# Linear attention's level rounds cut in halves within a new order of the engines, and the keys and values of the next attention projected earlier

## The diff under test

TensorE: a projection's two accumulating matmuls (`c` 0 and 1) become two entries of the order, and each `y` and `z` becomes two parts of 32 matmuls (`u` 0 to 7 and 8 to 15), between which other work may be put; the waits and signals stay with the first and last part, and the operations on VectorE stay whole. The order of a step is new on all four engines, with the strings `SLOTS` and `EVENTS` to match. `gnorm_w` no longer multiplies the gates (a GpSimd operation on 128x1536 in each unit) but the rows of `Wo`, once for each pair of units. The cross attention's key projection is issued behind the last matmul of the feed-forward, on banks 0 to 3, with all eight evictions on ScalarE (two ahead of the square root of the layer norm, six behind it); its values are projected behind the transposes of the normalised result, ahead of the queries. `x4_km` and `x4_vx` lie behind the feed-forward's buffers.

The diff, without the new strings, the new orders of ScalarE and VectorE, and the matching renames of waits:

```diff
-                def project(name, blk):
-                    if name == "pk0":
+                def project(name, blk, c):
+                    if c == 0 and name == "pk0":
                         pe.wait_ge(g3_w, 16 * (i // 2 + 1))
-                    p = take(pe, name, i)
-                    for c in range(DC):
-                        ins = pe.matmul(p[:, :], g3_kqv[:, c, blk * P:(blk + 1) * P],
-                                        h_T[:, c, i % 2 * 512:(i % 2 + 1) * 512]
-                                        .rearrange("p (c b t) -> p b c t", c=NC, b=NB), start=(c == 0), stop=(c == DC - 1))
-                    ins.then_inc(G[name], 1)
+                    p = bank_of(name, i) if c else take(pe, name, i)
+                    ins = pe.matmul(p[:, :], g3_kqv[:, c, blk * P:(blk + 1) * P],
+                                    h_T[:, c, i % 2 * 512:(i % 2 + 1) * 512]
+                                    .rearrange("p (c b t) -> p b c t", c=NC, b=NB), start=(c == 0), stop=(c == DC - 1))
+                    if c == DC - 1:
+                        ins.then_inc(G[name], 1)
...
-                def level_y(n):
-                    if n:
+                def level_y(n, part):
+                    if part:
+                        pass
+                    elif n:
...
-                    for u in range(U):
+                    for u in range(U // 2 * part, U // 2 * part + U // 2):
...
-                    ins.then_inc(G[f"y{n}"], 1)
-
-                def level_z(n):
-                    after(pe, f"m{n}", j)
-                    for u in range(U):
+                    if part:
+                        ins.then_inc(G[f"y{n}"], 1)
+
+                def level_z(n, part):
+                    if part == 0:
+                        after(pe, f"m{n}", j)
+                    for u in range(U // 2 * part, U // 2 * part + U // 2):
                         for q in range(4):
                             r = slice(BLK * q, BLK * q + BLK)
                             ins = pe.matmul(bank[1][r, u * 16:(u + 1) * 16], W_c[r, u, :], Yc[r, u, :],
                                             start=True, stop=True)
-                    ins.then_inc(G[f"z{n}"], 1)
+                    if part:
+                        ins.then_inc(G[f"z{n}"], 1)
...
@@ -1306,6 +1313,8 @@
 
                 def from_state(c):
                     after(pe, f"Sa{c - 1}" if c > 1 else "S0", j)
+                    if c > 1:
+                        after(pe, f"Q{c - 1}", j)
...
                 def outputs(x):
-                    pe.wait_ge(g3_wout, 16 * (k // 2 + 1))
+                    pe.wait_ge(g3_woscaled, k // 2 + 1)
...
                 if front:
-                    project("pk0", 0)
-                if back:
-                    level_y(0)
-                if front:
-                    project("pk1", 1)
-                if back:
-                    level_z(0)
-                if front:
                     exponents(1)
                 if back:
+                    level_y(0, 0)
+                    level_y(0, 1)
+                if front:
+                    project("pk0", 0, 0)
+                    exponents(0)
+                if back:
+                    level_z(0, 0)
+                    level_z(0, 1)
+                    gates(0)
+                if front:
+                    project("pk0", 0, 1)
+                if back:
+                    level_y(1, 0)
+                if front:
+                    project("pk1", 1, 0)
+                if back:
+                    level_y(1, 1)
                     tok_v(3)
+                if front:
+                    project("pk1", 1, 1)
+                if back:
+                    level_z(1, 0)
+                    tok_v(1)
+                    level_z(1, 1)
+                if front:
+                    project("pq1", 3, 0)
+                    project("pq1", 3, 1)
+                if back:
+                    level_y(2, 0)
                     tok_v(0)
-                    level_y(1)
-                if front:
-                    exponents(0)
-                if back:
-                    level_z(1)
-                if front:
-                    project("pq0", 2)
-                if back:
-                    level_y(2)
-                    tok_v(1)
-                    tok_v(2)
-                    level_z(2)
-                if front:
-                    project("pv0", 4)
-                if back:
-                    level_y(3)
+                    level_y(2, 1)
                 if outp:
                     outputs_T(0)
-                if back:
-                    level_z(3)
-                if front:
-                    project("pv1", 5)
+                if front:
+                    project("pv1", 5, 0)
+                if back:
+                    level_z(2, 0)
+                    tok_v(2)
+                    level_z(2, 1)
+                if front:
+                    project("pq0", 2, 0)
+                    project("pv1", 5, 1)
+                if back:
+                    level_y(3, 0)
+                    level_y(3, 1)
+                if front:
+                    project("pq0", 2, 1)
+                    project("pv0", 4, 0)
+                if back:
+                    level_z(3, 0)
+                    level_z(3, 1)
+                if front:
+                    project("pv0", 4, 1)
                 if back:
                     last_y()
                 if front:
-                    project("pq1", 3)
+                    tok_kq("tkk0", 0, 0)
+                    project("pv2", 6, 0)
                 if back:
                     last_z()
-                    gates(0)
-                if front:
-                    tok_kq("tkk0", 0, 0)
+                if front:
+                    project("pv2", 6, 1)
+                    tok_kq("tkk1", 1, 0)
                 if back:
                     deltas(0)
-                if front:
-                    tok_kq("tkk1", 1, 0)
+                    gates(2)
+                if outp:
+                    outputs_T(1)
+                if back:
+                    outer(0)
+                if outp:
+                    outputs_T(2)
+                if back:
+                    inner(0)
+                    from_state(1)
+                    gates(1)
                 if outp:
                     outputs_T(3)
                 if back:
-                    outer(0)
-                    gates(1)
-                    from_state(1)
-                if front:
-                    project("pv2", 6)
-                if back:
+                    gates(3)
                     deltas(1)
                 if front:
-                    tok_kq("tkq1", 1, 1)
-                if back:
-                    inner(0)
+                    products(1)
+                if back:
                     outer(1)
-                    gates(3)
+                    inner(1)
+                    from_state(2)
                 if outp:
-                    outputs_T(1)
-                if back:
-                    from_state(2)
+                    outputs(1)
+                if back:
+                    deltas(2)
+                if front:
+                    products(0)
+                if back:
+                    outer(2)
                 if front:
                     tok_kq("tkq0", 0, 1)
-                    products(1)
-                if back:
-                    deltas(2)
-                if outp:
-                    outputs_T(2)
-                if back:
-                    inner(1)
-                    outer(2)
-                if front:
-                    products(0)
                 if back:
                     inner(2)
-                    gates(2)
                     from_state(3)
                 if outp:
-                    outputs(1)
+                    outputs(0)
                 if back:
                     deltas(3)
-                if outp:
-                    outputs(0)
+                if front:
+                    tok_kq("tkq1", 1, 1)
                 if back:
                     inner(3)
...
                 def gated():
                     after(pool, "X3", k)
-                    after(pool, "gtw", k)
-                    after(pool, "oT2", k - 1)
+                    after(pool, "gs3", k)
+                    after(pool, "oT3", k - 1)
...
-                def weigh_gates():
-                    after(pool, "gs2", j)
-                    pool.tensor_tensor(gt[:, :, :], gt[:, :, :], g3_gn[:, :].unsqueeze(1).to_broadcast([P, U, DV]),
-                                       ALU.mult).then_inc(G["gtw"], 1)
+                def weigh_outputs():
+                    pool.wait_ge(g3_wout, 16 * (k // 2 + 1))
+                    for m in range(VC):
+                        ins = pool.tensor_tensor(g3_wo[:, m, :], g3_wo[:, m, :], g3_gn[:, m:m + 1].to_broadcast([P, D]), ALU.mult)
+                    ins.then_inc(g3_woscaled, 1)
...
                 if outp:
                     gated()
```

(194 more changed lines are left out.)

77 lines of the change are left out of this document (33 added, 44 removed), and 24 rows, old and new, of tables (EVENTS, SLOTS).

## The program it belongs to

```
def _L1_attn_ref(x, ...):            # 32 heads, DK 48, DV 96, 4 sequences of 256 tokens, D 256
    h = rmsnorm(x, rms1_w)
    q = short_conv(h @ Wq, conv_q_w); k = short_conv(h @ Wk, conv_k_w); v = short_conv(h @ Wv, conv_v_w)
    q, k = (l2norm(q), l2norm(k))
    g = -jnp.exp(A_log) * jax.nn.softplus(h @ Wa + dt_bias)
    beta = jax.nn.sigmoid(h @ Wb)
    o = gated_delta_rule(q, k, v, g, beta)      # S = S*exp(g); delta = (v - k S)*beta; S += k delta; o = q S
    gate = (h @ Wg).reshape(b, t, H, DV)
    o = rmsnorm(o, gnorm_w) * jax.nn.silu(gate)
    h2 = x + o.reshape(b, t, VD) @ Wo
    ff = rmsnorm(h2, rms2_w)
    return h2 + jax.nn.silu(ff @ W1) * (ff @ W3) @ W2

def _L1_xattn_ref(q, latent_kv, Wq, Wkv_expand, Wout):   # 16 heads
    qp = q @ Wq.T
    k, v = jnp.split(latent_kv @ Wkv_expand.T, 2, axis=-1)
    ...                                          # causal softmax attention, then @ Wout.T

x = _layernorm(x + _L1_attn_ref(x, ...))
x = _layernorm(x + _L1_xattn_ref(x, ctx_512, ...))
```

## The kernel as it stood

| | |
|---|---|
| median of 3 runs | 1925.43 us (1924.67 to 1927.84) |
| the profiled execution's own time | 1929.84 us |
| its span in the trace | 1928.1 us |
| mean granted TensorE clock | 0.885 of full speed |
| TensorE matmul busy | 1643.7 us (85%) |
| VectorE busy | 1173.1 us (61%) |
| ScalarE busy | 749.9 us (39%) |
| GpSimd busy | 504.7 us (26%) |
| chain that ended last | TensorE 77%, issue 10%, VectorE 8% |

### Profiler output for the unedited kernel

How to read it: one execution, slowest core, us unless ns; L and a number is a source line. 1 busy time by engine, 2 the same in 40 slices (tenths; PEclk the granted TensorE clock), 3 DMA queues, 4 the chain that set the end, 5 groups by cost and what they waited for, 6 DMA issues and landing times.

```text
span 1928.1 us, 65747 instructions
## 1 busy us (share of the span) xinstructions
PE 1643.7 (85%) x29468; PEld 1070.0 (55%) x29468; DVE 1173.1 (61%) x2245; ACT 749.9 (39%) x1386; POOL 504.7 (26%) x428
## 2 busy tenths in 40 slices
PE   7999959679799889889899989998987788988864
PEld 5666535435466566566556656655656535555432
DVE  4787654456666677567667667766765322432486
ACT  2354522443444435335434444443541231233264
POOL 4001100032343245135234234414423120100043
PEclk9899979788898899789889789978897889899896
DMA  3000001200000000000000000000000030000000
GB/s 87 1 2 2 1 25 40 88 1 22 4 11 22 12 11 30 3 12 30 4 12 30 3 12 30 11 6 28 11 3 12 1 105 0 1 1 1 1 0 22
DMA packets 24431, 33.62 MB, mean 17 GB/s; under 512 B 3955, under 2 KB 20323, under 8 KB 24163
## 3 DMA queue, kind: packets, MB, share of 16 engines
q1 hardware_dynamic: 24163, 29.54, 5.1%
HBM read 27.44 MB, written 1.05 MB: 15 GB/s over the span
## 4 chain that ended last, share of the span: by engine, by line
PE 77%; issue 10%; DVE 8%; ACT 2%; POOL 1%; DMA 0%; POOLq 0%; DVEq 0%; SPq 0%; ACTq 0%
PE ps L1204 14%; PE ps L1236 5%; PE ps L1345 5%; PE ps L1365 5%; PE ps L1225 5%; PE ps L871 3%; PE ps L423 3%; PE ps L1276 3%; PE ps L1303 3%; PE ps L1470 2%; PE ps L435 2%; PE ps L1314 2%; DVE arena L1934 2%; PE ps L1212 2%; PE ps L388 2%
## 5 line engine op out<-in xcount | busy, mean ns | idle before, releaser
L1833 DVE SCALAR_TENSOR_TENSOR arena<-arena,g_cw 128x512 f32<-128x512 f32 x336 | 314.3, 964 | 19.9 <-ACT arena L1514 18.0
L1204 PE MATMUL ps<-x_T,g_kqv 128*128 128x512 f32 x448 | 290.1, 783 | 4.5 <-DVE arena L1961 2.6
L1513 ACT ACTIVATE arena<-ps 128x512 f32<-128x512 f32 x112 | 66.6, 594 | 295.0 <-PE ps L1204 295.0
L1236 PE MATMUL ps<-arena 32*32 32x16 f32 x8192 | 104.7, 189 | 64.6 <-issue 61.0
L1236 PEld LDWEIGHTS ps<-arena 32*32 32x32 f32 x8192 | 92.7, 117 | 101.1 <-issue 81.4
L1204 PEld LDWEIGHTS ps<-x_T,g_kqv 128*128 128x128 f32 x448 | 96.3, 237 | 91.0 <-issue 84.9
L1225 PEld LDWEIGHTS ps<-arena 32*32 32x32 f32 x8192 | 85.1, 114 | 80.7 <-issue 55.4
L1225 PE MATMUL ps<-arena 32*32 32x16 f32 x8192 | 93.5, 186 | 26.2 <-issue 17.3
L1766 POOL TENSOR_TENSOR arena<-arena,minus_pairs 32x512 f32<-32x512 f32 x64 | 82.0, 1281 | 79.0 <-PE ps L1345 73.3
L1901 DVE TENSOR_TENSOR arena<-arena,ps 128x256 f32<-128x256 f32 x64 | 27.0, 422 | 124.0 <-PE ps L1236 124.0
L1345 PE MATMUL ps<-g_wg,x_T 128*128 128x384 f32 x256 | 101.1, 518 | 0.0
(11 more groups left out here) (340 smaller groups left out, 3429.3 us busy)
## 6 DMA issues: line engine op xcount, KB each, us to landing
g_kqv<-in_g_kqv SPq DMA_DIRECT2D x8, 896.0 KB, 4.7
g_wg<-in_g_wg SPq DMA_DIRECT2D x8, 384.0 KB, 3.0
g_wo<-in_g_wo SPq DMA_DIRECT2D x8, 384.0 KB, 3.1
m_wi<-in_m_wi SPq DMA_DIRECT2D x16, 128.0 KB, 2.2
arena<-in_f_w SPq DMA_DIRECT2D x2, 704.0 KB, 5.0
arena<-in_m_wgT SPq DMA_DIRECT2D x8, 176.0 KB
arena<-in_m_wuT SPq DMA_DIRECT2D x8, 176.0 KB
arena<-in_m_wdT SPq DMA_DIRECT2D x8, 176.0 KB
```

Source lines behind the costliest of these rows:

```text
L1204: ins = pe.matmul(p[:, :], g3_kqv[:, c, blk * P:(blk + 1) * P], h_T[:, c, i % 2 * 512:(i % 2 + 1) * 512] .rearrange("p (c b t) -> p b c t" ...
L1236: ins = pe.matmul(bank[1][r, u * 16:(u + 1) * 16], W_c[r, u, :], Yc[r, u, :], start=True, stop=True)
L1513: act.activation(x[:, m, :, PAD:], p, ACT.Copy)
L1833: dve.scalar_tensor_tensor(y[:, m, :, :], x[:, m, :, tap:tap + S], g3_cw[:, i // 2, w + m, tap:tap + 1], y[:, m, :, :], ALU.mult, ALU.add) ...
```

## On the chip

The kernel now needs 5.6% less time.

The changed kernel takes 1818.35 us (1815.16 to 1826.31) against 1926.63 us (1924.67 to 1930.76) for the kernel before: a ratio of 0.944, with a 95% interval of 0.941 to 0.948. That is 108 us less, and it lies outside the range I gave. The profiled execution took 1819.80 us, with a span of 1818.1 us and a mean granted clock of 0.931 (before: 0.885).

The account below looks back on a forecast made before the run. It took TensorE's own order to set the loop's pace, with matmuls filling about nine tenths of a 69.1 us step. The sum was 1925 - 29 (holes) - 11 (keys) = 1885 us, range 1848 to 1912 us.

Parts of the forecast that it names:

- the large unknown: TensorE's clock within a loop step, 0.72 over 23 us: steadier filling might give up to 6 us a step, or nothing.
- the 29 us: Loop: 40% of the 73 us TensorE idles ahead of z and y matmuls with nothing to wait for would go.
- the 11 us: Behind the feed-forward: keys moved into TensorE's 5.3 us hole at full clock, about 8 us instead of 14.02 on the path.
- unchanged waits for VectorE: Loop: the new order was to keep TensorE's waits for VectorE at about what they were.
- The second part: Cross attention: keys projected behind the feed-forward, values ahead of the queries; estimated at 11 us less.
- The feared loss: State-passing phase loses filling projections: 2 us more wait a step, holes stay, about 1945 us; slower given 0.06.

## Review

### Why the prediction was right in its direction and wrong in its size

**The main cause is TensorE's granted clock in the loop.** It rose from 0.89 to 0.97 over 15 steps, and the same matmuls took 864.3 instead of 929.2 us: 65 of the 110 us by which the traced executions differ (82 us in a second pair of executions of the same two loops, 943.5 and 861.7 us). The clock held because more large matmuls now stand between the level rounds of 32x32 matmuls, and none of the seven gaps is without one; before, two gaps had none. Three runs show it. With two of these fillings moved behind the rounds, work and the other engines' orders unchanged, the kernel took 1880.4 us instead of 1818.4, and the clock in the loop was 0.92. With four spare 128x512 matmuls a step added between the rounds of the kernel before, it took 1884.8 us instead of 1924.5, at 0.97 in the loop. With the same four in one piece ahead of the rounds it took 1977.6 us, at 0.89. Which of the gaps matters most wasn't tested: before, the clock fell ahead of the first gap that had no large matmul.

**The step that failed: the clock was left out of the sum.** The prediction named it "the large unknown", had seen 0.72 over 23 us of a step, and priced it at zero in the likeliest case and at up to 6 us a step beside it. It gave 65 / 15 = 4.3 us a step. With it the sum would have been 1925 - 29 - 11 - 65 = 1820 us, against 1818 measured; that the two agree so well is partly luck, since the 29 us were right only in the net and the 11 us aren't shown in the time of the whole kernel. The signs were in the profile before: in 14 of 15 steps the clock first fell 11 to 16 us behind the first `y`, and the diff puts more large matmuls ahead of that place and behind it. A fall that comes back at the same place in nearly all steps hangs on the program's order and not on chance, so a change of the order there had to be given a price.

**The range was also worked out wrongly.** Six us a step in 15 steps are 90 us, which leads from 1885 to 1795 us and not "near 1840"; the lower bound of 1848 us fits that slip, and the measured 1818 us lies between it and 1795.

**The holes: the net was right, its parts were not.** I took 29 us (40% of 73 us) and unchanged waits for VectorE. The holes ahead of `y` and `z` fell by 47.5 us, from 73.0 to 25.5, and all waits for VectorE grew by 14 us, from 28.6 to 42.8, with 18.0 us of them ahead of `z` for the first mask, where it had been 2.0. The idle time of the loop fell by 28.7 us. That this is the 29 us of the sum is luck: two errors cancelled.

**The halving is a detail.** With the four cut rounds whole again the kernel took 1817.7 us, the same as with them cut. It is what stands between the rounds that acts.

**The second part: its own stretch as forecast, the kernel hardly.** I expected 11 us less, since the keys were to be projected at full clock in a hole. The stretch became 14.8 us shorter (40.4 to 25.6 us), and the keys took 7.3 instead of 14.0 us. But put alone into the kernel before, the part gave 1922.3 against 1924.5 us, a ratio of 0.9996 with an interval from 0.9963 to 1.0028. Some 6 us come back behind the stretch in the traces (262.4 to 268.3 us, and 269.1 us with the part alone; 4.7 us in the means of four traces each), where the clock fell earlier: 0.77 and 0.72 in the fourth and fifth 30 us behind it, where it had been 0.94 and 0.77.

**The feared loss didn't come.** I had named 2 us more a step of waits for VectorE and ScalarE in the passage of the state, from lost filling. There the waits for VectorE were 22.7 us in 15 steps before (20.0 and 2.7) and are 15.4 us now (10.1, 4.7 and 0.6), with 1.3 us for ScalarE.

**What stays open** is what in the rounds lowers the clock, their small tiles or the short holes in them. Idle time alone doesn't order the runs: with the rounds whole the loop had 90.2 us idle and 0.96, with the two fillings out 88.7 us idle and 0.92. No run replaced the small matmuls by large ones of equal length. In the loop's last step, in which no projections are left, the clock stood at its lower level for 34.1 us in both kernels, with TensorE 71% busy; but there the idle time is larger too. The Trainium skill, in "TensorE: Matmul & The Clock Gate", section "HAM oscillation", puts such falls down to idle gaps between matmuls. This case agrees only in part: the fall at 991 us has holes of 0.8 and 1.2 us ahead of it, but no gap of the loop before was longer than 2.7 us, and TensorE counted as 90% busy in a loop whose clock was 0.89.

### What to carry to other kernels

Look at the granted clock by stretches within one step of a loop: where it falls at the same place in every step, price that fall in the sum, as the time of the large matmuls there at either level. Try to put large matmuls between runs of 32x32 matmuls: here it paid to fill every gap, and emptying two of seven cost 62 us. Whether a kernel suffers from this can be tried by adding spare matmuls in the gaps. If it gets faster with more work, and doesn't with the same work in one piece elsewhere, the place of the large matmuls is the cause. A gain read from one stretch isn't the kernel's until the stretch behind it is read too.

### What the runs showed of the hardware that was not expected

- TensorE's clock fell to half (1.2 of 2.4 GHz) again and again in a loop in which the engine was counted as 90% busy. Before the fall at 991 us it had done `y` and `z` rounds of 32x32 matmuls with one or two 128x512 matmuls between each two of them, and holes of 0.8 and 1.2 us: it was 86% busy from 977.4 to 991.2 us, and for 4.0 us of the last 6. In the first 14.6 us of a step of the changed kernel it was 91% busy, and the clock stayed at full.
- Added work made a kernel faster: about 54 us of spare matmuls in 15 steps shortened them by 32.9 us when spread out (1036.2 to 1003.3 us), and lengthened them by 58.3 us when put in one piece (to 1094.5 us).
- The holes inside runs of small matmuls, in which nothing is waited for, were fewer with more large matmuls between the runs: 73.0 us in the kernel before (61.1 in a second execution of the same loop), 69.1 us with the spare matmuls all ahead of the rounds, 50.3 us with them between the rounds, 48.9 us in the changed kernel with two gaps emptied, 25.5 us in the changed kernel.
